# Messages of a graph layer: landings in a ring of three, copied into PSUM ahead of the gather matmul

## What was changed

The gather lands in a ring of three buffers of its own (`LAND`). ACT copies a landing into the PSUM bank of the group, and PE accumulates its one-hot product on top, so that silu reads PSUM and the addition on DVE is gone. The one-hot by node is no longer turned: the sorted words are written to DRAM by word, each tile's source numbers are read back spread over 126 partitions (two groups at a time, three chunks held), and DVE compares them with the number of the partition. The addresses, the power and the shift are made for three groups at once (`RUN`). Messages have two buffers of their own, the rows ring falls from 8 to 6, the one-hot by edge is held for three groups, and the sums have a second PSUM bank. The steps lie further apart (normalise at 6 in place of 4, sums added at 10 in place of 7).

```diff
-RING = 8
+RING = 6
+RUN = 3
+LAND = 3
+CHUNK = 2
+CHUNKS = -(-GROUPS // CHUNK)
+HELD = 3
...
 # nodes_and_sort: the words go to DRAM by word, two of the four are turned
+                sp.wait_ge(words_odd if b % 2 else words_even, b // 2 + 1)
+                sp.dma_start(dram["tile_words"][:, b * P:b * P + n, :].rearrange("w t p -> t w p"),
+                             words_by_tile[0:n, b]).then_inc(kept["words_out"][min(b, 1)], 16)
...
-                for w in range(WORDS):
+                for w in range(2):
                     tr = pe.transpose(ps_s[b % 2][:, w * P:w * P + n], words[:, :, w], ident[0:n, 0:n])
...
 # messages, sync: the spread words
+            for c in range(CHUNKS):
...
+                if c >= HELD:
+                    sp.wait_ge(a_gathered, CHUNK * (c - HELD + 1))
...
+                sp.dma_start(onehot_t[0:BIN, c % HELD, 0:size].bitcast(F32), words[0:1, :].broadcast_to([BIN, size])
+                             ).then_inc(words_in[c % HELD], 16)
+                sp.dma_start(onehot_t[BIN:P, c % HELD, 0:size].bitcast(F32), words[1:3, :]
+                             ).then_inc(words_in[c % HELD], 16)
 # POOL
-                    if live(RING):
-                        hold(pool, part_ready, n - RING + 1)
-                    hold(pool, dst_ready, n + 1)
+                    if live(LAND):
+                        hold(pool, seeded, n - LAND + 1)
+                    if r % RUN == 0:
+                        hold(pool, dst_ready, run_of(j, r, 0)[0] + 1)
                     for i in range(2):
                         nc.gpsimd.indirect_dma_start(
-                            rows[r][:, i, :], None, dram["b_rows"],
+                            landed[r % LAND][:, i, :], None, dram["b_rows"],
...
-                if live(2):
+                if live(5) and (r - 5) % RUN == 0:
...
+                    nc.gpsimd.tensor_tensor(rstd[:, s:s + RUN, :], mv[:, s:s + RUN, :, 1], half[:], ALU.pow
+                                            ).then_inc(rstd_ready, 1)
 # ACT: order of a step: normalise (n-6), message silu (n-8), t_hi (n-6), silu (n-1), copy of the landing (n)
-                if live(0):
...
-                    nc.scalar.activation(onehot_t[:, k], ps_oh[:, 0:2 * P].rearrange("p (i n) -> p i n", i=2),
-                                         ACT.Copy).then_inc(onehot_t_ready, 1)
...
-                    g, x = n - 1, rows[(r - 1) % RING]
-                    act.wait_ge(pre_ready, g + 1)
-                    nc.scalar.activation(x[:], x[:], ACT.Silu).then_inc(silu_ready, 1)
+                    g, q = n - 1, (r - 1) % RING
+                    act.wait_ge(a_gathered, g + 1)
+                    nc.scalar.activation(rows[q][:].rearrange("p i f -> p (i f)"), ps_pre[q % 2][:], ACT.Silu
+                                         ).then_inc(silu_ready, 1)
+                if live(0):
+                    act.wait_ge(b_landed[r % LAND], 32 * (RING // LAND * j + r // LAND + 1))
+                    nc.scalar.activation(ps_pre[r % 2][:], landed[r % LAND][:].rearrange("p i f -> p (i f)"), ACT.Copy
+                                         ).then_inc(seeded, 1)
 # PE: order of a step: pre (n-1), turn of rows (n-6), sums (n-9), second product (n-7)
+                    pe.wait_ge(seeded, g + 1)
...
-                        pe.matmul(pre, onehot_t[:, k, i, :], a_hi[:, ds(b[i], 1), :].rearrange("p o f -> p (o f)"),
-                                  start=True, stop=False)
+                        pe.matmul(pre, hot, a_hi[:, ds(b[i], 1), :].rearrange("p o f -> p (o f)"),
+                                  start=False, stop=False, skip_group_check=True)
...
-                    for i in range(2):
-                        tr = pe.transpose(ps_oh[:, i * P:(i + 1) * P], onehot[:, r, i, :], ident[:])
-                    tr.then_inc(onehot_turned, 1)
 # DVE
+                if live(0) and r % CHUNK == 0:
...
+                    nc.vector.tensor_scalar(rows_of, rows_of.bitcast(F32), node_no[0:BIN, 0:1], None, ALU.is_equal
+                                            ).then_inc(onehot_t_ready, 1)
...
-                    nc.vector.tensor_copy(onehot[:, r, :, BIN:P], tiles[:, :, 2:4]).then_inc(onehot_ready, 1)
...
-                    x = rows[q][:].rearrange("p i f -> p (i f)")
-                    nc.vector.tensor_tensor(x, x, ps_pre[q % 2][:], ALU.add).then_inc(pre_ready, 1)
-            pipeline(dve, step, 7, turns=1)
+            pipeline(dve, step, 10, turns=2)
```

More of the change, by code:

```diff
@@ L108, in gnn_ffn @@
                 "iota": edges.enter_context(nc.sbuf_tensor("iota", [P, P], F32)),
+                "node_no": edges.enter_context(nc.sbuf_tensor("node_no", [P, 8], F32)),
+                "words_out": [edges.enter_context(nc.semaphore(f"words_out{b}")) for b in range(2)],
             }
@@ L162, in nodes_and_sort @@
         ones = sb("ones", [P, P])
+        words_at = nc.sbuf_base
         w1a = sb("w1a", [P, KC, D])
@@ L275, in nodes_and_sort @@
         assert at[0] <= pay_at + 4 * PIECES * PIECE * WORDS
+        at[0] = words_at
+        words_by_tile = early_sb("words_by_tile", [P, BLOCKS, WORDS - 1, P])
+        assert at[0] <= nc.sbuf_base
         banks = ctx.enter_context(nc.psum_tensor("banks", [P, 6 * 512], F32))
@@ L330, in nodes_and_sort @@
         by_tile_turned = sem("by_tile_turned")
+        words_even = sem("words_even")
+        words_odd = sem("words_odd")
         slots_even = sem("slots_even")
@@ L402, in _ @@
             sp.wait_ge(wc_ready, 1)
+            sp.wait_ge(filled, 16)
             for table, row in ((a_hi, wc_hi), (a_lo, wc_lo)):
@@ L451, in _ @@
             nc.gpsimd.memset(zero[:], 0.0).then_inc(pool_consts, 1)
-            pool.wait_ge(pool_consts, 13)
+            nc.gpsimd.iota(kept["node_no"][:], [[0, 8]], base=0, channel_multiplier=1,
+                           allow_small_or_imprecise_dtypes=True).then_inc(pool_consts, 1)
+            pool.wait_ge(pool_consts, 14)
             nc.gpsimd.memset(low_half[0:P // 2, :], 1.0).then_inc(masks_cut, 1)
@@ L559, in _ @@
                                  ACT.Copy)
+            act.wait_ge(a_lo_ready, BINS)
             for b in range(1, BLOCKS, 2):
                 n = min(P, TILES - b * P)
+                act.wait_ge(by_tile_in[b], 16)
+                nc.scalar.activation(words_by_tile[0:n, b],
+                                     by_tile[0:n, b, :].rearrange("t (p w) -> t w p", w=WORDS)[:, 1:, :], ACT.Copy
+                                     ).then_inc(words_odd, 1)
                 act.wait_ge(by_tile_turned, b + 1)
                 nc.scalar.activation(slots[:, b * P:b * P + n, :],
-                                     ps_s[1][:].rearrange("p (w t) -> p t w", w=WORDS)[:, 0:n, :], ACT.Copy
+                                     ps_s[1][:, 0:2 * P].rearrange("p (w t) -> p t w", w=2)[:, 0:n, :], ACT.Copy
                                      ).then_inc(slots_odd, 1)
@@ L932, in _ @@
                 n = min(P, TILES - b * P)
+                dve.wait_ge(by_tile_in[b], 16)
+                nc.vector.tensor_copy(words_by_tile[0:n, b],
+                                      by_tile[0:n, b, :].rearrange("t (p w) -> t w p", w=WORDS)[:, 1:, :]
+                                      ).then_inc(words_even, 1)
                 dve.wait_ge(by_tile_turned, b + 1)
                 nc.vector.tensor_copy(slots[:, b * P:b * P + n, :],
-                                      ps_s[0][:].rearrange("p (w t) -> p t w", w=WORDS)[:, 0:n, :]
+                                      ps_s[0][:, 0:2 * P].rearrange("p (w t) -> p t w", w=2)[:, 0:n, :]
                                       ).then_inc(slots_even, 1)
@@ L952, in sem @@
             return ctx.enter_context(nc.semaphore(name))
-        tile_bin = sb("tile_bin", [1, TABLE_P * TABLE_C], I32)
+        tile_bin = node_rows[BIN:BIN + 1].rearrange("p b f -> p (b f)")[:, 0:TABLE_P * TABLE_C].bitcast(I32)
         dst_row = sb("dst_row", [P, RING, 2], I32)
-        onehot = sb("onehot", [P, RING, 2, P])
-        onehot_t = sb("onehot_t", [P, 2, 2, P], F32R)
-        rows = [sb(f"rows{r}", [P, 2, D]) for r in range(RING)]
         st6 = sb("st6_m", [P, 2, 6])
@@ L961, in messages @@
         rstd = sb("rstd_m", [P, RING, 2])
+        moved = sb("moved", [P, RUN, 2])
         shift = sb("shift", [P, RING, 2])
-        half = sb("half_m", [P, 2])
-        one = sb("one_m", [P, 1])
+        half = sb("half_m", [P, RUN, 2])
+        onehot_t = sb("onehot_t", [P, HELD, CHUNK * 2 * P], F32R)
+        landed = [sb(f"landed{r}", [P, 2, D]) for r in range(LAND)]
+        rows = [sb(f"rows{r}", [P, 2, D]) for r in range(2)]
         t_hi = sb("t_hi", [P, 2, 2, KC, P], F32R)
         t_lo = sb("t_lo", [P, 2, 2, KC, P], F32R)
+        msgs = [sb(f"msgs{r}", [P, 2, D]) for r in range(2)]
+        rows += [sb(f"rows{r}", [P, 2, D]) for r in range(2, RING)]
+        onehot = sb("onehot", [P, 3, 2, BIN])
         def psum(name, n=2, width=512):
```

(186 more changed lines are left out.)

37 lines of the change are left out of this document (17 added, 20 removed).

## The computation

```python
x   = concat(h[src], h[dst], edge_weight)        # h: 6250 x 256, layer-normed
msg = silu(x @ mW1 + mb1)                        # first layer: split into h@W1a, h@W1b, weight row
msg = layer_norm(msg, ln_g, ln_b)
msg = silu(msg @ mW2 + mb2)
agg = segment_sum(msg, src, 6250)
h   = h + (silu(concat(h, agg) @ uW1 + ub1) @ uW2 + ub2)
# then: x + h, a layer norm, top-2 of 8 experts, and the sum of both
```

## Baseline

| what | us |
|---|---|
| time, median of 3 runs (2659.55 to 2669.79) | 2663.87 |
| span of the profiled execution | 2660.1 |
| busy over the span: PE, DVE, ACT, POOL | 2021.8, 2100.5, 1692.5, 1766.6 |
| one indirect gather of 128 rows on POOL, mean of 838 | 1.004 |
| addition of the landed rows on DVE (line 1240), mean of 419 | 0.656 |
| two shift operations on DVE (line 1192), mean of each in 1000 to 1400 us | 0.214 |
| copy of the one-hot by ACT (line 1082), mean in 1000 to 1400 us | 0.382 |
| power on POOL (line 1045), mean of 419 | 0.732 |

### Its profile

How to read it: one execution, slowest core, us unless ns; L and a number is a source line. 1 busy time by engine, 2 the same in 40 slices (tenths; PEclk the granted TensorE clock), 3 DMA queues, 4 the chain that set the end, 5 groups by cost and what they waited for, 6 DMA issues and landing times. The chain is left out here.

```text
span 2660.1 us, 63199 instructions
## 1 busy us (share of the span) xinstructions
PE 2021.8 (76%) x14160; PEld 1862.6 (70%) x14161; DVE 2100.5 (79%) x6765; ACT 1692.5 (64%) x3817; POOL 1766.6 (66%) x2247
## 2 busy tenths in 40 slices
PE   0000595008999999999999999999999969819990
PEld 0000484007999999999999999999999857719980
DVE  9995474028999999999999999999999837746766
ACT  5440121027888888888888888888888835518870
POOL 0007777737887878878878878788788714765660
PEclk9999998558999999999999999999999989959995
DMA  5000243012222222222222222222222354534548
GB/s 162 0 0 9 72 145 95 6 37 73 73 73 72 71 71 73 73 71 71 73 71 73 72 70 73 71 73 72 70 74 72 69 166 123 149 113 140 159 141 296
DMA packets 139315, 230.56 MB, mean 87 GB/s; under 512 B 33241, under 2 KB 88991, under 8 KB 138964
## 3 DMA queue, kind: packets, MB, share of 16 engines
q0 software_dynamic: 60672, 139.93, 18.1%
q1 hardware_dynamic: 69508, 81.69, 10.1%
q10 hardware_dynamic: 9040, 7.85, 0.9%
HBM read 167.41 MB, written 61.73 MB: 86 GB/s over the span
## 5 line engine op out<-in xcount | busy, mean ns | idle before, releaser
L1035 POOL DMA_INDIRECT rows<-b_rows,dst_row x838 | 841.5, 1004 | 229.8 <-issue 146.8
L1162 PE MATMUL ps_z<-w_hi,t_hi 128*128 128x256 f32 x1676 | 547.2, 326 | 0.0
L1149 PE MATMUL ps_agg<-rows,onehot 128*126 128x256 f32 x1676 | 454.4, 394 | 18.8 <-DVE node_rows L1184 16.3
L1163 PE MATMUL ps_z<-w_lo,t_hi 128*128 128x256 f32 x1676 | 468.0, 279 | 0.0
L1164 PE MATMUL ps_z<-w_hi,t_lo 128*128 128x256 f32 x1676 | 467.7, 279 | 0.0
L1068 ACT ACTIVATE rows<-rows,shift,rstd_m 128x256 f32<-128x256 f32 x838 | 452.5, 587 | 0.0
L1184 DVE TENSOR_TENSOR node_rows<-node_rows,ps_agg 126x256 f32 x838 | 345.3, 412 | 105.4 <-issue 88.7
L460 POOL DMA_INDIRECT sorted_edges<-pay,place x245 | 240.9, 983 | 279.7 <-DVE place L802 199.5
L1095 ACT ACTIVATE rows<-rows 128x512 f32<-128x512 f32 x419 | 265.0, 632 | 188.3 <-DVE rows L1240 182.9
L1149 PEld LDWEIGHTS ps_agg<-rows,onehot 128*126 128x126 f32 x1676 | 281.2, 187 | 74.2 <-DVE node_rows L1184 23.8
L1045 POOL TENSOR_TENSOR rstd_m<-mv_m,half_m 128x2 f32<-128x2 f32 x419 | 306.8, 732 | 35.0
(11 more groups left out here) (316 smaller groups left out, 4359.4 us busy)
## 6 DMA issues: line engine op xcount, KB each, us to landing
x_e<-by_expert SPq DMA_DIRECT2D x56, 260.0 KB, 3.0
rows<-b_rows,dst_row POOLq DMA_INDIRECT x838
y_back<-y_rows SPq DMA_DIRECT2D x49, 252.0 KB
b_rows<-b_out SPq DMA_DIRECT2D x50, 126.0 KB
u_rows<-u_out SPq DMA_DIRECT2D x50, 126.0 KB
xh_rows<-xh_out SPq DMA_DIRECT2D x50, 126.0 KB
u_row_up<-u_rows SPq DMA_DIRECT2D x50, 126.0 KB
xh_row_up<-xh_rows SPq DMA_DIRECT2D x50, 126.0 KB
```

What stands on the lines that cost most here:

```text
L1035: nc.gpsimd.indirect_dma_start(rows[r][:, i, :], None, dram["b_rows"], bass.IndirectOffsetOnAxis(ap=dst_row[:, r, i:i + 1], axis=0)).then_ ...
L1149: mm = pe.matmul(ps_agg[0:BIN, i * D:(i + 1) * D], onehot[:, q, i, 0:BIN], rows[q][:, i, :], start=True, stop=True)
L1162: pe.matmul(z, t_hi[:, k, i, c, :], w2_hi[:, c, :], start=(c == 0), stop=False)
L1163: pe.matmul(z, t_hi[:, k, i, c, :], w2_lo[:, c, :], start=False, stop=False)
```

## Forecast, written ahead of the run

ACT's loop of 3.43 us, with PE's 3.40, was to bound the message loop at about 3.45 us a group: 0.19 x 419 = 80 us saved, some 8 us lost at the ends, giving 2592 us (2550 to 2645, 8 times in 10).

## On the chip

Run time went up by 2.4%.

| what | before | after |
|---|---|---|
| time, median of 4 runs, us | 2664.33 | 2728.38 (2725.61 to 2732.00) |
| ratio to before, 95% interval | | 1.0237 (1.0218 to 1.0256): slower |
| span of the profiled execution, us | 2660.1 | 2730.2 |
| message loop, first gather to last addition of sums, us | 600.4 to 2148.7: 1548.3 | 601.0 to 2214.3: 1613.3 |
| groups in 1000 to 1400 us (t_lo), us a group | 110, 3.64 | 105, 3.81 |

The medians differ by 64 us, the two profiled executions by 70.1 (2730.2 - 2660.1). Of these 65.0 lie in the message loop (1613.3 - 1548.3); 4.5 lie behind it, in stages that the change does not touch, and are not explained here. In the loop 11 us come at the start: the first addition of sums comes 33.5 us after the first gather in place of 22.2 (634.5 and 622.6 us in the trace).

The account below looks back on a forecast made before the run.

Parts of the forecast that it names:

- PE alone would then allow 3.40 us: Message loop: taking the one-hot's transposes off PE saves 0.24 us, so PE allows 3.40 us a group instead of 3.64.
- ACT becomes the narrow place: Message loop: ACT's loop of normalise, PE's transposes, t_hi, silu, landing copy (0.63 us) and addresses takes 3.43 us.
- DVE falls to an estimated 2.8 us: Message loop: DVE loses the 0.66 us addition and most shift work, gains half a compare, needs 2.8 us a group.
- The sum: Message loop: ACT's 3.43 and PE's 3.40 us together give about 3.45 us a group, 0.19 less.
- The deeper pipeline and the words' trip through DRAM should cost some 8 us: At the ends, once: the deeper pipeline and writing and rereading the words through DRAM add some 8 us.
- The way named to the other side: Message loop: three landings, slowed gathers, ACT waits; period 3.75 us, about 2718 us; slower by over 0.5%: chance 0.09.

## Review

### Why the prediction was wrong

The main cause of the outcome, shown: DVE reads two bin numbers into registers for each group, which holds its sequencer for 1.4 us. The kernel before did this beside the addition of the landed rows, the shift, the one-hot and a copy, and there TensorE (PE) was busy 393 of 400 us, so that taking the loads out brought only 10 us (2656.9 us). The change removes or moves that work and puts the loads behind a shift that waits for its own product in every third step. There DVE stands idle for up to 1.5 us; `t_lo`, the low part of the rows that PE needs for its second product, comes late, and PE's weight loads wait for it, 27.3 us of 400 in those steps. With the bin numbers neither loaded nor used as addresses (all sums go to one bin), the changed kernel took 2556.0 us in place of 2728.4; with the loads kept and only the addresses fixed it took 2693.4, so some 137 us are the loads and some 35 us the addressing. With the loads merely moved ahead of the shift's wait it took 2641.7 us.

Point by point:

- "PE alone would then allow 3.40 us" without the one-hot's transposes: right. With the loads and their addressing taken out PE was busy 399 of 400 us, at 3.36 us a group.
- "ACT becomes the narrow place", a chain of 3.43 us with a copy of 0.63: the copy was well sized (0.61 us), but the chain does not bind above PE: with DVE's loads and addressing out, 3.36 us a group were reached with the same work on ACT.
- "DVE falls to an estimated 2.8 us" was the step that failed. DVE's busy time fell as said, to 302 of 400 us for 105 groups, 2.9 us each. But it was taken as the engine's whole cost: the register loads were put at nothing without a reason, though the trace before showed 22.4 us of 400 in which DVE stood idle ahead of the additions that need them. In the kernel after, that idle time is 71.1 us; with the 302.3 busy it makes 373 us, 3.56 a group where 2.8 was forecast, and most of the rest (22.6 us) is DVE waiting for PE. Steps without a shift took 3.47 us, those with one 4.46. The sum forecast 3.45 us a group; over the whole loop it was 3.78, and 0.33 x 418 steps = 138 us accounts for the miss of 136 (2728.4 against 2592).
- "The deeper pipeline and the words' trip through DRAM should cost some 8 us": the time from the first gather to the first addition of sums grew by 11 us, nearly as forecast.
- The way named to the other side, late landings in a ring of three, did not happen, though its 2718 us lie near the measured time. Over the whole loop ACT waited for landings 7.4 us, in five waits, and a gather landed in 2.8 us at the median, while the DMA share rose from 0.25 to 0.36. A right-looking time for that mechanism would have been a wrong reason.

Of the 172 us, moving the loads gave back 87 and the addressing holds some 35; the remaining 50 or so, if the two simply add, are loads that still lie bare where they were moved to. That remainder, and how the 87 us split between the idle time itself and the later start of t_lo, was not measured apart.

### What to carry to other kernels

An engine's step is not its busy sum. Here register loads and address arithmetic took DVE's sequencer 1.4 us a group, which the profile does not count as busy, and they were free only while queued work lasted. Before thinning an engine's work, look in the trace at what its register loads lie under (their records are there, uncounted), and keep enough work queued in front of them that has no wait of its own. Splitting an operation into two with a wait between them cost more here than both durations (0.13 and 0.17 us), because loads stood behind the second: moving them ahead of that wait gave 87 us.

### What the runs showed that was not expected

- A pair of loads took 1.4 us on DVE, only 0.31 us of it per load in the record of the load itself (0.30 in the kernel before, where the table lay in another partition); the rest is register arithmetic and a bounds check around each, and the pauses between. It did not show among DVE's busy times at all.
- The power on POOL is not flat in its width: 128x2 took 0.73 us, 128x6 1.35 us, so one for three groups costs 0.45 us a group.
- PE too reads two bin numbers a group, and in the changed kernel waited 29.9 us of 400 for "issue" ahead of its first product; with DVE's loads and their addressing out and PE's loads kept, that fell to 2.1 us. That PE then had work queued over its loads again is likely, but was not tried by itself; PE's own loads do not set the pace by themselves, since with them in place PE was busy 399 of 400 us in that run.
